# Two graph-attention layers: exponential buffers that turn by one each group, with GpSimd adding key tiles 1 to 3 into the first

### Which function is being tuned?

```python
def _layernorm(x, axis=-1, eps=1e-05):
    m = jnp.mean(x, axis=axis, keepdims=True)
    v = jnp.var(x, axis=axis, keepdims=True)
    return (x - m) / jnp.sqrt(v + eps)
...
    x = -0.0002928 + 1 * jax.random.normal(jax.random.fold_in(_gk, 1), (16, 512, 256), jnp.float32)
...
    def _L0_gnn_ref(h, W, a, adj):
...
        Wh = jnp.matmul(h, W)
...
        e = _leaky(s_i[:, :, None] + s_j[:, None, :])
        e = jnp.where(adj > 0, e, jnp.float32(-9000000000000000.0))
        attention = jax.nn.softmax(e, axis=1)
        h_prime = jnp.einsum('bij,bjf->bif', attention, Wh)
        return _leaky(h_prime)

    def _L1_gnn_ref(x, adj, Wq, Wk, Wv, Wg, bg):
...
        q = (x @ Wq.T).reshape(b, n, NH, DK)
        k = (x @ Wk.T).reshape(b, n, NH, DK)
        v = (x @ Wv.T).reshape(b, n, NH, DK)
        scores = jnp.einsum('bqhd,bkhd->bhqk', q, k) / jnp.sqrt(jnp.float32(DK))
        mask = (adj != 0)[:, None, :, :]
        scores = jnp.where(mask, scores, -jnp.inf)
        attn = jax.nn.softmax(scores, axis=-1)
        c = jnp.einsum('bhqk,bkhd->bqhd', attn, v).reshape(b, n, h)
        gate = jax.nn.sigmoid(jnp.concatenate([c, x], axis=2) @ Wg.T + bg)
        return gate * x + (1.0 - gate) * c
    x = _layernorm(x + _L0_gnn_ref(x, L0_gnn_W, L0_gnn_a, adj), axis=-1)
    x = _layernorm(x + _L1_gnn_ref(x, adj, L1_gnn_Wq, L1_gnn_Wk, L1_gnn_Wv, L1_gnn_Wg, L1_gnn_bg), axis=-1)
    return x
```

### Which lines change?

- The buffers of `probs` turn: key tile kt of group number G = 2n + g lies in buffer (G + kt) mod 4.
- GpSimd adds key tiles 1, 2 and 3 each into the buffer of key tile 0, as soon as key tile 0 has had its values product and the other tile its exponentials. It does so for groups (0, 0), (0, 1) and (1, 0), and for tile 1 of (1, 1). VectorE's two adds of group (1, 0) go; of group (1, 1) it adds tile 2 into tile 0, and the row sums take buffers 0 and 3.
- TensorE's row sums of a group come in the next group, after its exponential tile 12; its score tiles come one place further ahead of the exponential tiles, and the values product of a key tile later. ScalarE places masks at most three tiles ahead.
- GpSimd normalises group (0, 0) in VectorE's place, and splits the third weight matrix before its first `rstd0`; TensorE turns x1 of graph 0 before the last layer-0 product of graph 1.

```diff
@@ -50,7 +50,6 @@
 
 ORDER = tuple((kt, h4) for heads in ((0, 1), (2, 3)) for kt in (0, 1) for h4 in heads) + tuple(
     (kt, h4) for kt in (2, 3) for h4 in range(GH))
-POOL_HEADS = 2
 FOUR_BANKS = range(S_TILES, 3 * S_TILES - GH)
 
 PLACED_IN_GROUP = (0, 1, 5, 9, 13)
@@ -287,6 +286,10 @@
 
             return ORDER.index((kt, GH - 1)) + 1
 
+        def buffer_of(n, g, kt):
+
+            return (GROUPS * n + g + kt) % NT
+
         w_splits = ((wq_hi, wq_lo), (wk_hi, wk_lo), (wv_hi, wv_lo), (wgx_hi, wgx_lo))
         block = ctx.enter_context(nc.Block())
 
@@ -510,29 +513,31 @@
                 for h4 in range(GH):
                     s = GH * g + h4
                     last = pe.matmul(av_ps[DK * h4:DK * h4 + DK, :], v[:, n, kt, DK * s:DK * s + DK],
-                                     probs[:, kt, h4, :], start=(kt == 0), stop=(kt == NT - 1),
+                                     probs[:, buffer_of(n, g, kt), h4, :], start=(kt == 0), stop=(kt == NT - 1),
                                      skip_group_check=True)
                 last.then_inc(av_done, 1)
 
-            def add_to_sums(n, g, kt, first):
-
-                if kt == first:
-                    if n or g:
-                        pe.wait_ge(sums_turned, GROUPS * n + g)
-                    pe.wait_ge(max_lo_made, min(2 * (GROUPS * n + g) + 5, PARTS))
-                    if n:
-                        pe.wait_ge(probs_added_dve, 2 * (g + 1))
-                    else:
-                        pe.wait_ge(probs_added, (NT - 1) * (g + 1))
+            def sum_buffer(n, g, kt, start, stop):
+
                 pe.wait_ge(probs_ready, S_TILES * (GROUPS * n + g) + exps_of(kt))
                 for h4 in range(GH):
-                    last = pe.matmul(misc_ps[DK * h4:DK * h4 + DK, :], ones32, probs[:, kt, h4, :],
-                                     start=(kt == first), stop=(kt == NT - 1), skip_group_check=True)
-                if kt == NT - 1:
+                    last = pe.matmul(misc_ps[DK * h4:DK * h4 + DK, :], ones32, probs[:, buffer_of(n, g, kt), h4, :],
+                                     start=start, stop=stop, skip_group_check=True)
+                if stop:
                     last.then_inc(sums_ready, 1)
 
             def row_sums(n, g):
-                add_to_sums(n, g, NT - 1, NT - 1)
+                group = GROUPS * n + g
+                if group:
+                    pe.wait_ge(sums_turned, group)
+                pe.wait_ge(max_lo_made, min(2 * group + 5, PARTS))
+                pe.wait_ge(probs_added, min((NT - 1) * (group + 1), (NT - 1) * (GROUPS * B - 1) + 1))
+                if group < GROUPS * B - 1:
+                    sum_buffer(n, g, 0, True, True)
+                else:
+                    pe.wait_ge(probs_added_dve, 1)
+                    sum_buffer(n, g, 0, True, False)
+                    sum_buffer(n, g, NT - 1, False, True)
 
             def gate_x(n, ft, ct):
 
@@ -627,34 +632,33 @@
 
             def group_but_last_values(n, g, scores, last):
 
-
+                part = 2 * (GROUPS * scores[0] + scores[1])
                 score_tiles(*scores, 0, 2)
+                st_tile(n, g, 0)
+                st_tile(n, g, 1)
                 attend_values(*last, NT - 1)
-                for i in range(GH):
-                    st_mask(n, g, i)
-                    if i % 2:
-                        score_tiles(*scores, 2 + i // 2, 1)
-                for kt in range(NT - 1):
-                    for h4 in range(GH):
-                        if kt:
-                            st_mask(n, g, GH * kt + h4)
-                        st_scores(n, g, GH * kt + h4)
-                        if kt:
-                            score_tiles(*scores, GH * kt + h4 + 2 + kt // 2, 1)
-                        elif h4 % 2:
-                            score_tiles(*scores, GH + h4 // 2, 1)
-                    if kt:
-                        attend_values(n, g, kt - 1)
-                        score_tiles(*scores, 5 * kt + 5, 1)
-                    if kt == 1:
-                        turn_maxima(2 * (GROUPS * scores[0] + scores[1]))
-                row_sums(*last)
-                for h4 in range(GH):
-                    st_tile(n, g, GH * (NT - 1) + h4)
-                    if h4 == 1:
-                        turn_maxima(2 * (GROUPS * scores[0] + scores[1]) + 1)
+                for i in range(2, 8):
+                    score_tiles(*scores, i, 1)
+                    st_tile(n, g, i)
+                score_tiles(*scores, 8, 1)
+                attend_values(n, g, 0)
+                for i in range(8, 12):
+                    score_tiles(*scores, i + 1, 1)
+                    st_tile(n, g, i)
+                    if i == 9:
+                        turn_maxima(part)
+                score_tiles(*scores, 13, 1)
+                attend_values(n, g, 1)
+                score_tiles(*scores, 14, 1)
+                for i in range(12, S_TILES):
+                    st_tile(n, g, i)
                     if n:
-                        gate_x(0, h4 // CT, h4 % CT)
+                        gate_x(0, (i - 12) // CT, i % CT)
+                    if i == 12:
+                        score_tiles(*scores, 15, 1)
+                        row_sums(*last)
+                    if i == 13:
+                        turn_maxima(part + 1)
                 attend_values(n, g, NT - 2)
 
             pe.wait_ge(ident_made, 2)
@@ -683,9 +687,9 @@
             attend0(1, 0)
             attend0(1, 1)
             attend0(1, 2)
-            attend0(1, 3)
             turn_x1(0, 0)
             turn_x1(0, 1)
+            attend0(1, 3)
             pe.wait_ge(weights_split, 2)
             project_q(0, 0)
             project_k(0, 0)
@@ -735,33 +739,34 @@
             group_but_last_values(0, 1, (1, 0), (0, 0))
             group_but_last_values(1, 0, (1, 1), (0, 1))
 
+            st_tile(1, 1, 0)
+            st_tile(1, 1, 1)
             attend_values(1, 0, NT - 1)
             pe.wait_ge(wgc_loaded, LDMA)
             for half in range(2):
                 for ft in range(CT):
                     gate_c(0, 0, half, ft)
-            for h4 in range(GH):
-                st_tile(1, 1, h4)
-                gate_c(0, 1, h4 // CT, h4 % CT)
+            for i in range(4):
+                st_tile(1, 1, i + 2)
+                gate_c(0, 1, i // CT, i % CT)
+            for i in range(6, 8):
+                st_tile(1, 1, i)
+                gate_x(1, 0, i % CT)
+            attend_values(1, 1, 0)
+            for i in range(8, 10):
+                st_tile(1, 1, i)
+                gate_x(1, 1, i % CT)
             row_sums(1, 0)
-            for h4 in range(GH):
-                st_tile(1, 1, GH * 1 + h4)
-                if h4 < 2:
-                    gate_x(1, 0, h4)
-            attend_values(1, 1, 0)
-            for h4 in range(GH):
-                st_tile(1, 1, GH * 2 + h4)
-                if h4 < 2:
-                    gate_x(1, 1, h4)
+            for i in range(10, 12):
+                st_tile(1, 1, i)
             attend_values(1, 1, 1)
-            for h4 in range(GH):
-                st_tile(1, 1, GH * 3 + h4)
-                if h4 < 2:
-                    turn_result(0, h4)
-                if h4 == 2:
+            for i in range(12, S_TILES):
+                st_tile(1, 1, i)
+                if i < 14:
+                    turn_result(0, i % CT)
+                if i == 14:
                     attend_values(1, 1, 2)
-            add_to_sums(1, 1, 0, 0)
-            add_to_sums(1, 1, NT - 1, 0)
+            row_sums(1, 1)
             attend_values(1, 1, NT - 1)
             for ft in range(CT):
                 gate_c(1, 0, 0, ft)
@@ -839,29 +844,21 @@
                 act.copy(st_ps_of(tile), mask_k[:, tile // SCORES, ORDER[tile % S_TILES][0], :]
                          ).then_inc(mask_placed, 1)
 
-            def place_masks(n, g):
-
-                for i in range(2):
-                    place_mask(S_TILES * (GROUPS * n + g) + i)
-
             def exp_tiles(n, g, first, count=GH):
                 group = GROUPS * n + g
                 for i in range(first, first + count):
                     kt, h4 = ORDER[i]
                     tile = S_TILES * group + i
-                    if group and h4 == 0:
-                        act.wait_ge(av_done, NT * (group - 1) + kt + 1)
-                        if kt == NT - 1:
-                            act.wait_ge(sums_ready, group)
-                        elif group == GROUPS * B - 1 and kt:
-                            act.wait_ge(probs_added_dve, (None, 2, 1)[kt])
-                        else:
-                            act.wait_ge(probs_added, (NT - 1) * (group - 1) + kt + 1)
+                    if group and h4 == 0 and kt < NT - 1:
+                        act.wait_ge(av_done, NT * (group - 1) + kt + 2)
+                        act.wait_ge(probs_added, (NT - 1) * (group - 1) + kt + 1)
+                    elif group and h4 == 0:
+                        act.wait_ge(sums_ready, group)
```

(78 more changed lines are left out.)

### Where does the old version spend its time?

One profiled execution on the slowest core, in us unless ns is written; L12 is line 12 of the kernel. 1 busy time (PEld: TensorE's weight loads), 2 busy tenths in 40 slices (PEclk: granted clock), 3 DMA queues, 4 the chain that ended last, 5 costly groups with the idle time before them and its releaser, 6 DMA issues.

```text
span 161.1 us, 2301 instructions; the slowest of 8 cores (157.7 to 161.1 us)
## 1 busy us (share of the span) xinstructions
PE 144.6 (90%) x765; PEld 94.3 (59%) x765; DVE 117.0 (73%) x301; ACT 81.7 (51%) x159; POOL 72.3 (45%) x82
## 2 busy tenths in 40 slices
PE   4999999995998989999999599998999999998850
PEld 4789999884777557764425234344438566643650
DVE  0559597786898699897729348489775498998592
ACT  3124967205225244276684647446765359862722
POOL 3305180081227920000199960999968300764621
PEclk9999999999999999999999759999999999999997
DMA  4999998000099930059119900000000000000303
GB/s 75 256 349 280 331 312 285 23 0 0 28 243 224 225 67 2 0 156 221 24 19 243 194 1 1 5 4 0 0 2 5 1 0 0 0 2 4 116 14 130
DMA packets 9665, 15.48 MB, mean 96 GB/s; under 512 B 949, under 2 KB 3253, under 8 KB 9654
## 3 DMA queue, kind: packets, MB, share of 16 engines
q1 hardware_dynamic: 9654, 15.34, 36.2%
HBM read 7.87 MB, written 1.05 MB: 55 GB/s over the span
## 4 chain that ended last, share of the span: by engine, by line
PE 57%; POOL 15%; DMA 8%; DVE 7%; ACT 5%; SPq 3%; issue 2%; POOLq 1%; DVEq 0%; ACTq 0%
POOL probs L1287 13%; PE s_ps L461 8%; PE av_ps L512 7%; PE st_ps L493 5%; DMA att<-in_xT 5%; PE s_ps L416 4%; PE st_ps L484 4%; DMA k_stack<-xs 4%; PE work_ps L379 4%; PE work_ps L426 4%; SPq L306 3%; PE work_ps L553 2%; PE misc_ps L416 2%; PE av_ps L416 2%; PE s_ps L396 2%
## 5 line engine op out<-in xcount | busy, mean ns | idle before, releaser
L1047 DVE CUSTOM_DVE_ANT_0 s_ps<-s_ps,mask_q 128x512 f32<-128x512 f32 x64 | 43.9, 704 | 15.2 <-PE s_ps L461 14.9
L1287 POOL TENSOR_TENSOR probs<-probs 128x512 f32<-128x512 f32 x28 | 35.3, 1291 | 30.1 <-PE av_ps L512 29.5
L861 ACT ACTIVATE probs<-st_ps 128x512 f32<-128x512 f32 x50 | 28.8, 600 | 25.1 <-PE st_ps L493 21.3
L461 PE MATMUL s_ps<-k_stack,q_stack 96*128 96x512 f32 x64 | 28.3, 452 | 2.1 <-DVE row_max L1047 1.7
L493 PE MATMUL st_ps<-q_stack,k_stack 98*128 98x512 f32 x50 | 26.5, 548 | 0.0
L461 PEld LDWEIGHTS s_ps<-k_stack,q_stack 96*128 96x128 f32 x64 | 12.3, 196 | 17.3 <-DVE row_max L1047 10.1
L512 PE MATMUL av_ps<-probs,v 128*32 128x512 f32 x128 | 17.7, 632 | 0.3 <-ACT probs L861 0.3
L484 PE MATMUL st_ps<-mask_k,ident_bf 128*128 128x512 bf16 x35 | 13.9, 396 | 0.1
L1093 DVE TENSOR_TENSOR probs<-probs 128x2048 f32<-128x2048 f32 (+1 forms) x4 | 8.9, 2218 | 2.7 <-PE av_ps L512 2.3
L493 PEld LDWEIGHTS st_ps<-q_stack,k_stack 98*128 98x128 f32 x50 | 10.1, 202 | 1.0 <-ACT st_ps L839 0.4
L484 PEld LDWEIGHTS st_ps<-mask_k,ident_bf 128*128 128x128 bf16 x35 | 3.4, 98 | 11.9 <-ACT probs L861 7.6
(11 more groups left out here) (195 smaller groups left out, 309.8 us busy)
## 6 DMA issues: line engine op xcount, KB each, us to landing
q_stack<-q_parts SPq DMA_DIRECT2D x12, 256.0 KB, 4.7
k_stack<-xs SPq DMA_DIRECT2D x12, 256.0 KB, 5.9
probs<-in_adjT SPq DMA_DIRECT2D x2, 1024.0 KB, 11.3
adj_in<-in_adj SPq DMA_DIRECT2D x2, 1024.0 KB, 14.4
att<-in_xT SPq DMA_DIRECT2D x2, 512.0 KB, 9.0
y<-in_x SPq DMA_DIRECT2D x2, 512.0 KB, 14.6
out_x<-out_sb SPq DMA_DIRECT2D x4, 256.0 KB, 2.2
w_in<-in_w SPq DMA_DIRECT2D x1, 256.0 KB, 3.4
```

The lines of the kernel that those rows point to most:

```text
L461: pe.matmul(s_ps[:, tile % 2, :], q_stack[0:96, n, s, qt * P:(qt + 1) * P], k_stack[0:96, n, s, :], start=True, stop=True).then_inc(s_read ...
L861: act.activation(probs[:, kt, h4, :], st_ps_of(tile), ACT.Exp, scale=SCALE).then_inc(probs_ready, 1)
L1047: dve.tensor_tensor_reduce(s_ps[:, tile % 2, :], s_ps[:, tile % 2, :], mask_q[:, n, i % NT, :], 1.0, 2 * MASKED, ALU.add, ALU.max, row_max ...
L1287: last = pool.tensor_tensor(probs[:, kt, h4], probs[:, kt, h4], probs[:, kt - 1, h4], ALU.add)
```

### What were the times without the change?

| What | Before |
|---|---|
| median of 3 runs, us | 163.48 |
| the profiled execution's own time, us | 163.22 |
| its span on the slowest core (core 3), us | 161.1 |
| spans of the 8 cores, us | 157.7 to 161.1 |
| PE (TensorE) busy, share of the span | 144.6 us, 90% |
| DVE (VectorE) busy | 117.0 us, 73% |
| ACT (ScalarE) busy | 81.7 us, 51% |
| POOL (GpSimd) busy | 72.3 us, 45% |
| GpSimd's adds into `probs` (L1287), one of 128x512 | 28 x 1.29 us |
| GpSimd's adds on the chain that ended last | 13% of the span |

### Faster or slower?

Run time went down by 3.0%.

The changed kernel takes 0.970 of the time of the kernel before, 95% interval 0.966 to 0.973. Two executions took 157.73 and 158.20 us; 0.970 of the 163.48 us of before is 158.5 us.

What follows compares the result with a forecast made beforehand. The prediction took a chain starting at GpSimd's adds to bound the kernel between 80 and 127 us. Gains of 6.3 us, less 0.7 for the layer-0 move and 0.5 for late releases, gave net 5.1 us: 158.4 us, from 155.4 to 161.6.

Steps and rivals of the forecast that it cites:

- The main mechanism: Between 80 and 127 us, GpSimd's 5 us adds hold up the next group's exponentials; earlier adds and renamed buffers remove the 2.0 us stall.
- the move at the head: Layer 0: the last product moved behind the turning of x1 puts that turning ahead on the chain, costing 0.7 us.
- The walk of GpSimd's adds: Groups (0, 0), (0, 1), (1, 0): at 5.1 us per add, GpSimd ends near 91, 107 and 125 us.
- buffers released late: In the groups: 0.5 us taken off the gain for releases that come late.
- The clock behind the stall: TensorE from 88 to somewhat beyond 96 us: lost clock goes with the 2.0 us stall, 2.9 us on the slowest core.
- the scores that come one place ahead: TensorE's order in the groups: scores asked one place ahead may bring 0.5 us more.
- the idle TensorE of group (1, 0): Group (1, 0): 0.9 us of idle TensorE goes.
- the removal of that group's VectorE adds: Group (1, 0): VectorE's adds were beside a busy TensorE, so removing them brings little.
- The forecast's terms for the groups: In the groups: stall 2.0, clock 2.9, idle TensorE 0.9 and earlier scores 0.5 us, summing to 6.3 us gained.
- The ending on the other side: Group (1, 0): GpSimd, with three adds and normalising, falls behind, TensorE's clock drops again, and the time ends at 164.5 us.

### Where the prediction held, and which step failed

The forecast was 158.4 us, from 155.4 to 161.6, and faster by over 2% as the likely outcome. The kernel takes 0.970 of 163.48 us, which is 158.5 us. The main mechanism was right. One term of the forecast's sum was too small because it left a mechanism out, and that the sum came out so near is in part luck.

**The main cause** of the gain is that GpSimd's adds no longer hold up the exponentials. Before, two adds of 5 us each ran to 90.1 us, and the exponentials of key tile 1 of group (0, 1) waited for the second; TensorE stood idle for 2.0 us, and on six of the eight cores its granted clock fell to half behind that. Over the stretch of groups, from the values product of key tile 2 of the first group to the last values product, the slowest core went from 65.4 to 58.7 us. With adds of half the length, and the kernel before otherwise kept in order and buffers, that stretch took 60.2 us: 5.2 of the 6.7 us. (Its whole time, 158.15 us, ratio 0.972, is as good as the changed kernel's because it does not pay for the move at the head, told below.) With the changed kernel's adds started late again it took 174.4 us, ratio 1.070, in spite of its turned buffers; a part of that is a wait of 4.7 us for the add of the last group, which this edit moved too.

**The step that failed: the cost of the move at the head.** The forecast was that turning x1 ahead of the last layer-0 product costs 0.7 us, since ScalarE still handles that product before x1, and it put nothing for the clock behind this longer gap. The 0.7 us were right: the first projection came 18.86 us after the first layer-0 product in place of 18.16, on all cores. But TensorE now idles 2.58 us there in place of 1.87, and on five of eight cores the granted clock then fell (0.57 or 0.58 from 40 to 44 us), which lengthened the way to the groups by 1.0 us. So the term measured 1.7 us on the slowest core, where the forecast had 0.7. With the old order put back there, the clock stayed at 1.00 on all eight cores and the ratio was 0.961 in place of 0.970: 1.4 us by the ratios, 1.0 us between the profiled executions. The slow clock adds less to the kernel's time than to its core's, as the three cores whose clock held, with later inputs, ended only 0.2 to 0.6 us before the slowest.

**The walk of GpSimd's adds held.** The forecast had them end near 91, 107 and 125 us for the three groups; they ended at 92.1, 107.5 and 125.7. It took off 0.5 us for buffers released late. None of that reached TensorE: ScalarE waited once, 1.0 us.

**The clock behind the stall was sized a little high, and for the slowest core only.** The forecast put the stall at 2.0 us and the clock at 2.9 us. Before, core 3 (clock 0.50 from 92 to 96) needed 65.4 us for the stretch of groups, and core 1, with the same stall of 1.98 us and full clock behind it, 62.9 us: the clock cost 2.5 us. As the slowest core sets the time, that counts; it is also most of the 3.4 us between the cores' spans before, which after are 0.7 us apart.

**The order of TensorE's program was sized rightly as small.** The forecast gave the scores that come one place ahead 0.5 us; putting the old order back into the changed kernel lengthened the stretch by 0.6 us.

**VectorE's part was half seen.** The forecast gave the idle TensorE of group (1, 0) 0.9 us, and called the removal of that group's VectorE adds of little worth. Before, this idle time was 0.30 and 0.56 us of waiting for VectorE's row maxima, and with GpSimd's adds halved 0.30 and 0.49 us of it stayed, so it was not the wait of the exponentials for GpSimd's adds that made it; with the work taken off VectorE and TensorE's old order only the 0.30 us was left. The forecast had no term for the last group, whose row sums waited 0.55 us for a VectorE add before, 0.56 us with halved adds, and not at all in the changed kernel. These two waits, 0.49 and 0.56 us, account for the 0.9 us between the 60.2 us with halved adds and the 59.2 us of the changed kernel with TensorE's old order. In all, TensorE's idle time inside the stretch of groups fell from 3.8 us to 0.2 us.

**Why the sum still came out.** The forecast's terms for the groups add to 6.3 us, measured are 6.7. These 6.7 us, less 0.7 and 1.0 at the head and 0.5 in the last stretch, and 1.0 us of earlier inputs on the core that was slowest, are 5.5 us of span, where the forecast had 5.1. The 1.0 us of clock that was left out was made up by the 0.5 us taken off for late releases, by the 0.4 us more in the groups and by the inputs; that these offset each other is luck, and not insight. The ending on the other side that the forecast named, GpSimd falling behind with its three adds and the clock falling again, to 164.5 us, didn't come: between 76.8 and 125.7 us GpSimd idles only in gaps of 0.17 us, but the releases come in time. The run with late adds shows that the margin is small: with the first add at 80.1 in place of 76.8 us, and the later ones held back likewise, ScalarE waited 12.1 us for adds and the kernel took 7% more than before.

### What carries over to other kernels?

An engine that is off the path by its busy share (GpSimd, 45%) can set the end by when it frees buffers. Ask of each of its jobs when it could start and which buffer it releases, and let it accumulate into the buffer that is needed last; here the groups took 58.7 us in place of 65.4 while GpSimd's busy time grew from 72.3 to 86.8 us. When work is moved ahead of a product to fill a gap, look at what the reading engine does in its fixed order: ScalarE's order was not changed with TensorE's, and so the move lengthened the gap it was put in, by 0.7 us, and on five cores the granted clock fell behind it.

### What did the runs show of the hardware?

The same wait need not cost the same on each core. Before, all eight cores idled 1.98 to 2.01 us near 90 us; on cores 1 and 7 the clock stayed at 1.00, on core 3 it fell to 0.50 for 92 to 96 us. After, every core idled 2.58 us before the first projection, and five fell to half clock. With 1.87 us of idle time in that place no core fell, neither before, nor with halved adds, nor with the old order put back. The two levels in the rows, 0.50 and 1.00, are 1.2 and 2.4 GHz; the Trainium skill, in "TensorE: Matmul & The Clock Gate", section "What's actually happening", says that a gate lets through a part of the clock's pulses by how busy the array has been, and the trace agrees: in the profiled executions each fall to half clock began in or behind idle time of TensorE.

A GpSimd add of a whole key tile (128x2048 in four instructions) took 5.0 us, a VectorE add of the same size 2.29 us while GpSimd was idle. The Trainium skill gives 4497 and 2293 ns for such an add in "GPSIMD Engine Reference", section "Elementwise — side-by-side cycle accounting", and the trace agrees for VectorE; in four pieces GpSimd needs half a microsecond more.

VectorE's multiplications of 128x256 stretched beside GpSimd's adds. Before, its timeline on core 3 has one normalisation of 128x256 while an add runs, one that starts between two adds, and two while GpSimd is idle:
```profile
108.85 1.07 DVE L1084 TENSOR_TENSOR y<-y,rec 128x256 f32<-128x256 f32 x1
...
111.10 0.41 DVE L1084 TENSOR_TENSOR y<-y,rec 128x256 f32<-128x256 f32 x1
...
135.07 0.76 DVE L1084 TENSOR_TENSOR y<-y,rec 128x256 f32<-128x256 f32 x2
```
In the changed kernel two of them that fell beside an add took 2.50 us together, from 118.35. Not all of VectorE's work does this: the row maxima, which read the scores and the mask, took 0.67 to 0.73 us each between 105 and 116 us, beside the same adds.
